# A wait for the convolution's evictions, split by PSUM bank ahead of the first projections

## The chip, the cores and the metric

The kernel runs on all 8 cores of one Trainium2 chip, each with two of the 16 images and no exchange between cores. The time is device microseconds of the slowest core. Engines go by the profile's names: PE (TensorE; PEld its weight loads), DVE (VectorE), ACT (ScalarE), POOL (GpSimd), SP (SyncE, which only issues transfers here).

## The reference, cut to what matters

```python
# layer 0: a dynamic depthwise 7x7 convolution, with its residual
x = x + depthwise_conv(gn(x), filters_from(gn(x)))         # (16, 512, 64, 64)
# layer 1: double attention, with its residual
xf = gn(x).reshape(b, 512, 4096)
A  = WA @ xf + bA                                           # 128 x 4096 per image
Bm = softmax(WB @ xf + bB, over the 128 rows)
Vm = softmax(WV @ xf + bV, over the 128 rows)
Z  = (A @ Bm.T) @ Vm
x  = x + WR @ Z + bR
```

gn is a group norm of 32 groups of 16 channels, over all pixels. The 512 channels are four tiles of 128, so each group lies within one tile, and a tile can be normalized once its own channels have been convolved and measured.

## The kernel before, in words

Each engine has an instruction stream of its own, written out by hand, and semaphores order them. All of it is done image by image (`image(i, more)` in each stream).

**Convolution.** The 512 channels go in 32 packs of 16 (`PACKS`). Per pack PE multiplies Toeplitz matrices that VectorE builds from the filters (line 1363) with the normalized image that SyncE fetches from DRAM (line 541), 72 matmuls (line 1659), into PSUM bank k % 4 (`B_RING`), and signals `pack_done`. So packs 28, 29, 30 and 31 end in banks 0, 1, 2 and 3. ScalarE evicts a pack with four activations (line 976), each counted in `ys_ready`, then issues its store to DRAM (line 980). From there the rows come back in image layout (lines 600 to 608 and 966, `fetch_y`, which waits for the stores), VectorE measures them (line 1173) and the four tiles' scales are formed one after the other: the mean and spread are averaged over groups by two small steps on PE (`average_mean`, lines 1517 and 1519; `average_spread`, line 1525), ScalarE takes the root (line 822), VectorE forms the scales (lines 1103 to 1114). Between packs ScalarE also normalizes the tiles that have their scales (line 826, called by `high`), in the order of `HIGHS_AT`: four activations follow pack 30's and pack 31's turn each.

**Split into halves.** A normalized piece of 512 pixels is stored as a float16 high half (ScalarE, line 843) and a float16 low half (line 1144 on VectorE, line 716 on GpSimd), counted in `lo_ready` (tiles 0 to 2) and `lo3_ready` (tile 3). GpSimd also writes full-precision normalized pieces (line 694).

**Projections.** The pixels go in 32 groups of 128 (`nt`). For each, the projection onto 384 rows (A, B, V) needs three matmuls per channel tile (high x high, high x low, low x high), all at line 1683 in `mix`. Much of this is done early, while tile 3 and then its scales are still under way:

1. `PREFILL` = 5 groups, tiles 0 and 1 (6 matmuls of 384 columns each), accumulate in banks 0 to 3 for nt 0 to 3 and in bank 6 for nt 4 (`qkv_bank`). Ahead of them stand the waits of lines 1702 to 1707: split weights, loaded weights, all evictions of the convolution, and ten low halves.
2. `PARTIAL` = 12 more groups (`partial(j)`, nt = 5 + j), tiles 0 and 1 again, with a bias matmul in front (line 1698): seven matmuls each, in banks 4 and 5 in turn. ScalarE evicts each (line 1001, `part_read`), and partial j waits for the eviction of partial j - 2. Ahead of the first of these evictions ScalarE's stream has the root of tile 2, the last fetches, and two `high` of tile 2, which wait for VectorE's scales (`norm_ready`); behind each of the first six evictions it has one more `high`.
3. Behind partial 7 the five groups of step 1 get tile 2 (15 matmuls). Behind partial 10 come `average_mean` and `average_spread` of tile 3.
4. The loop over all 32 groups (from line 1721) adds what is left, first waiting for tile 3's low halves, and VectorE, ScalarE and GpSimd make the softmaxes from it (lines 1440 to 1443, 1030, 724); `attend` (lines 1672 and 1676) lags four groups behind.

Then the attention's output is multiplied out (line 1761), added to the image (lines 1480 and 1487) and stored; with image 1 this goes side by side with the split of image 2.

`apart(eng)` only adds one to a semaphore that nobody waits for; it stands between two waits.

Of the kernel before, what the change touches and what calls it, by code (L numbers as in the profile page):

```python
# [48 lines left out]
PACK = CHUNK // PIX  # L49
PC = GC * PACK  # L50
PACKS = C // PC
# [51 lines left out]
PREFILL = NR + 1  # L103
# [60 lines left out]
def conv_attention_program(nc, x, KwT, Kb, c0T, c0b, lnw, lnb, c1T, c1b, w1T, b1, WRT, bR, out):  # L164
    with ExitStack() as ctx:
# [3 lines left out]
        def sem(name):  # L169
            return ctx.enter_context(nc.semaphore(name))  # L170
# [185 lines left out]
        ys_ready = sem("ys_ready")  # L356
# [18 lines left out]
        def apart(eng):  # L375

            eng.sem_inc(turnstile, 1)
# [1125 lines left out]
        def _(pe):  # L1503
# [63 lines left out]
            def image(i, more):  # L1567
# [111 lines left out]
                def mix(o, nt, tiles, fresh, last):  # L1679

                    for t in tiles:
                        for lo, wt in ((0, W1h), (0, W1l), (1, W1h)):
                            mm = pe.matmul(o, pixels(1, t, nt, lo), wt[:, t, :],  # L1683
                                           start=(fresh and t == tiles[0] and lo == 0 and wt is W1h),
                                           stop=(last and t == tiles[-1] and lo == 1))
                    return mm

                def qkv(nt):

                    return bank[qkv_bank(nt)][:, 0:QKV]  # L1690
# [10 lines left out]

                pe.wait_ge(w1_split, i + 1)
                pe.wait_ge(w1_in, (i + 1) * 32)
                pe.wait_ge(ys_ready, (i + 1) * PACKS * PACK)

                early_phases = (PREFILL - 1) // SH + 1
                pe.wait_ge(lo_ready, i * LAST + (CT - 3) * CHUNKS + early_phases)
                for nt in range(PREFILL):
                    mix(qkv(nt), nt, range(CT - 2), True, False)
                pe.wait_ge(b1_split, 1)  # L1710
                for j in range(PARTIAL):
# [68 lines left out]
            for i in range(B - 1):  # L1780
                image(i, True)
            image(B - 1, False)


# [47 lines left out]
```

## Time and profile before

| | |
|---|---|
| median of 3 runs (lowest to highest) | 810.86 us (807.07 to 811.05) |
| the profiled execution's own time | 813.35 us |
| its span on the slowest core, core 4 (fastest: core 0) | 811.6 us (795.3) |
| PE matmul busy; VectorE; ScalarE; GpSimd | 616.0 (76%); 528.8 (65%); 407.2 (50%); 211.2 us (26%) |
| mean granted TensorE clock, core 4 | 0.895 of 2.4 GHz |
| HBM traffic over the span | 175 GB/s |

Matmuls overlap, and a group's duration in the timeline runs from its first start to its last end. The idle time in brackets is that of the engine just before the group, with the instruction whose signal ended it. Times are from the span's start, on core 4 unless a core is named. The granted clock (PEclk) is a share of 2.4 GHz.

### The profile page before, as it was taken

How to read it: one execution, taken by the hardware profiler on the slowest of the kernel's cores; microseconds unless marked ns; L12 is line 12 of the kernel's file. 1: busy time of each engine (PE TensorE's matmuls, PEld its weight loads, DVE VectorE, ACT ScalarE, POOL GpSimd, SP SyncE). 2: the span in 40 equal slices, each digit the busy share in tenths (PEclk: the TensorE clock that was granted, in tenths of full speed). 3: DMA queues.
4: the chain of work that ended last, by engine and by line, in shares of the span. 5: the costliest groups of instructions: out<-in, count | busy, mean ns of one | idle time of the engine just before them, and what ended most of it. 6: DMA issues, size and time to landing. Idle time of an engine off the chain costs nothing.

```text
span 811.6 us, 19330 instructions; the slowest of 8 cores (795.3 to 811.6 us)
## 1 busy us (share of the span) xinstructions
PE 616.0 (76%) x7832; PEld 508.3 (63%) x7832; DVE 528.8 (65%) x1057; ACT 407.2 (50%) x891; POOL 211.2 (26%) x206
## 2 busy tenths in 40 slices
PE   0234763978978978699878687498979986789995
PEld 0234763978977974376634486498979984456641
DVE  4775764554747565689788775455666774495486
ACT  0767870322235667586676477033325566686500
POOL 2777050000001213542376511000001222363200
PEclk9966895998989998889999978599998998889998
DMA  8935114979998952076089894589999964000028
GB/s 269 318 138 234 54 46 130 235 164 244 242 225 216 219 161 75 0 240 229 1 237 294 246 360 155 162 227 235 265 272 232 221 168 130 1 2 1 1 117 297
DMA packets 147082, 143.37 MB, mean 177 GB/s; under 512 B 42416, under 2 KB 128944, under 8 KB 141744
## 3 DMA queue, kind: packets, MB, share of 16 engines
q1 hardware_dynamic: 104208, 109.89, 46.5%
q10 hardware_dynamic: 42784, 32.24, 15.8%
q8 instruction: 62, 1.02, 0.5%
q14 instruction: 28, 0.23, 0.1%
HBM read 81.27 MB, written 60.82 MB: 175 GB/s over the span
## 4 chain that ended last, share of the span: by engine, by line
PE 40%; DMA 20%; DVE 18%; ACT 10%; issue 4%; SPq 3%; ACTq 2%; POOL 1%; DVEq 0%; POOLq 0%
PE bank L1683 16%; PE bank L1659 14%; DMA convolved<-YS 6%; DMA XS<-normalized 5%; DMA TW<-convolved 4%; DVE N L1487 4%; PE bank L1582 3%; ACT YS L976 3%; SPq L554 2%; ACT N L826 2%; PE bank L1602 2%; DVE ST L1173 2%; PE bank L1672 2%; DVE N L1132 2%; ACTq L966 2%
## 5 line engine op out<-in xcount | busy, mean ns | idle before, releaser
L976 ACT ACTIVATE YS<-bank,VB 128x128 f32<-128x128 f32 x256 | 95.9, 454 | 179.5 <-PE bank L1659 117.2
L1659 PE MATMUL bank<-XS,TW 128*128 128x120 f16 (+1 forms) x2304 | 148.6, 231 | 46.0 <-DMA XS<-normalized 25.8
L1659 PEld LDWEIGHTS bank<-XS,TW 128*128 128x128 f16 x2304 | 144.2, 104 | 48.5 <-DMA XS<-normalized 27.3
L1683 PE MATMUL bank<-N 128*128 128x384 f16 x768 | 149.9, 345 | 19.2 <-ACT YS L976 12.1
L1659 PE MATMUL bank<-XS,VB 128*128 128x120 f16 (+1 forms) x2304 | 136.3, 221 | 7.4 <-DVE VB L1363 3.8
L1659 PEld LDWEIGHTS bank<-XS,VB 128*128 128x128 f16 x2304 | 131.9, 99 | 8.6 <-issue 5.3
L1683 PEld LDWEIGHTS bank<-N 128*128 128x128 f16 x768 | 78.7, 103 | 70.2 <-issue 23.2
L716 POOL TENSOR_TENSOR N<-N 128x512 f16<-128x512 f32 x20 | 23.8, 1192 | 321.6 <-ACT N L826 321.6
L1363 DVE COPY TW<-RAW 32x1536 f16<-32x1536 f16 x88 | 49.5, 563 | 70.2 <-PE bank L1659 56.4
L826 ACT ACTIVATE N<-X,NRM 128x512 f32<-128x512 f32 (+1 forms) x96 | 72.7, 804 | 38.5 <-DMA convolved<-YS 19.8
L1173 DVE BATCH_NORM_STATS2 ST<-X 128x6 f32<-128x512 f32 x128 | 80.3, 678 | 11.7 <-DMA X<-convolved 8.0
L1761 PE MATMUL bank<-VB,XS 128*128 128x512 f32 x128 | 62.8, 626 | 13.2 <-DVE RAW L1480 11.2
L1030 ACT ACTIVATE TW<-TW,NM 128x128 f32<-128x128 f32 x128 | 50.0, 391 | 32.2 <-DVE NM L1443 31.8
L1363 DVE COPY VB<-RAW 32x1536 f16<-32x1536 f16 x88 | 50.3, 571 | 20.6 <-PE bank L1659 15.1
L724 POOL TENSOR_SCALAR TW<-TW,RR 128x128 f32<-128x128 f32 x64 | 38.5, 601 | 73.8 <-DVE RR L1426 73.8
L1761 PEld LDWEIGHTS bank<-VB,XS 128*128 128x128 f32 x128 | 21.7, 193 | 49.6 <-DVE RAW L1480 26.6
L1582 PE MATMUL bank<-IDh,N 128*128 128x128 f16 x512 | 43.0, 234 | 3.0 <-DVE TW L1150 1.4
L863 ACT ACTIVATE XS<-bank 128x1024 f16<-128x1024 f16 x32 | 32.5, 1022 | 25.3 <-PE bank L1582 25.3
L1602 PE MATMUL bank<-TW,XS 128*128 128x98 f16 (+1 forms) x512 | 30.3, 203 | 7.8 <-DVE TW L1262 4.9
L1582 PEld LDWEIGHTS bank<-IDh,N 128*128 128x128 f16 x512 | 33.6, 106 | 3.7 <-issue 1.5
L1440 DVE SCALAR_TENSOR_TENSOR TW<-bank,B 128x384 f32<-128x384 f32 x40 | 21.9, 548 | 18.7 <-PE bank L1683 18.4
L1672 PE MATMUL bank<-TW 128*128 128x128 f32 x128 | 26.2, 290 | 9.9 <-ACT TW L1013 9.5
(166 smaller groups left out, 947.4 us busy)
## 6 DMA issues: line engine op xcount, KB each, us to landing
XS<-normalized SPq DMA_DIRECT2D x64, 288.0 KB, 5.6
X<-x SPq DMA_DIRECT2D x16, 1024.0 KB, 15.8
convolved<-YS ACTq DMA_DIRECT2D x64, 256.0 KB, 4.9
X<-convolved ACTq DMA_DIRECT2D x56, 256.0 KB, 6.9
RAW<-filters SPq DMA_DIRECT2D x160, 60.0 KB, 4.7
normalized<-N SPq DMA_DIRECT2D x4, 2304.0 KB, 8.8
normalized<-N SPq DMA_DIRECT2D x8, 1152.0 KB, 16.3
out<-RAW SPq DMA_DIRECT2D x16, 512.0 KB, 5.5
```

What stands on the lines that cost most here:

```text
L724: pool.tensor_scalar(AE[:, s, 2 * MID:], AE[:, s, 2 * MID:], RR[:, s, 1:2], None, ALU.mult).then_inc(v_scaled, 1)
L826: return act.activation(o, x, ACT.Identity, scale=NRM[:, 0, t:t + 1], bias=NRM[:, 1, t:t + 1])
L976: act.activation(YS[:, s, at], bank[k % B_RING][:, at], ACT.Identity, scale=SCM[:, n:n + 1], bias=MCM[:, n:n + 1]).then_inc(ys_ready, 1)
L1030: act.activation(AE[:, s, at], TB[:, s, at], ACT.Exp, bias=NM[:, s, m:m + 1], accum_out=SS[:, s, m:m + 1]).then_inc(exp_done, 1)
L1173: v.bn_stats(ST[:, t, k, :], X[:, t, k * CHUNK:(k + 1) * CHUNK]).then_inc(stats, 1)
L1363: v.tensor_copy(bass.AP(into, g * PHASES * tp + t_at + g * SH, [[tp, PHASES], [TOEP, PACK], [ROWS * GC * SH, 2 * FB], [GC * SH, ROWS], [1, ...
L1582: mm = pe.transpose(half[T_BANK[nt % NR]][:, a:a + P], pixels(0, t, nt, lo), IDh[:, :])
L1602: mm = pe.matmul(bank[4][:, t * 2 * KK:t * 2 * KK + n], XT[:, nt % NR, a:a + P], EX[:, nt, :, :].rearrange("p h k -> p (h k)")[:, 0:n], st ...
L1659: mm = pe.matmul(o, lhs, rhs, start=(n == 0 and wl == 0 and xl == 0), stop=(n == len(blocks) - 1 and wl == 1))
L1672: pe.matmul(bank[4][:, 0:MID], AE[:, s, 0:MID], AE[:, s, MID:2 * MID], start=(nt == 0), stop=(nt == NT - 1)).then_inc(gd_done, 1)
L1683: mm = pe.matmul(o, pixels(1, t, nt, lo), wt[:, t, :], start=(fresh and t == tiles[0] and lo == 0 and wt is W1h), stop=(last and t == tile ...
L1761: pe.matmul(bank[O_BANK[k % 4]][:, :], GT[:, t * P:(t + 1) * P], V[:, j * CHUNK:(j + 1) * CHUNK], start=True, stop=True).then_inc(o_done, 1)
```

## The change

The projections of step 1 come in the order bank 6, 0, 1, 2, 3. Ahead of them the wait is for the evictions of packs 0 to 30; the wait for pack 31's stands directly in front of group 3, whose bank pack 31 has used. Each group's own matmuls, and everything behind them, are as before.

```diff
                 pe.wait_ge(w1_split, i + 1)
                 pe.wait_ge(w1_in, (i + 1) * 32)
-                pe.wait_ge(ys_ready, (i + 1) * PACKS * PACK)
+                pe.wait_ge(ys_ready, i * PACKS * PACK + (PACKS - 1) * PACK)
 
                 early_phases = (PREFILL - 1) // SH + 1
                 pe.wait_ge(lo_ready, i * LAST + (CT - 3) * CHUNKS + early_phases)
-                for nt in range(PREFILL):
+                for nt in (4, 0, 1, 2, 3):
+                    if nt == 3:
+                        apart(pe)
+                        pe.wait_ge(ys_ready, (i + 1) * PACKS * PACK)
                     mix(qkv(nt), nt, range(CT - 2), True, False)
```

## Rows read from the trace of the kernel before

**Rows 1.** The page's costliest groups: the projection matmuls; busy, mean ns | idle before, releaser

```profile
L1683 PE MATMUL bank<-N 128*128 128x384 f16 x768 | 149.9, 345 | 19.2 <-ACT YS L976 12.1
```

**Rows 2.** What PE waited for: us in total, times, longest

```profile
PE bank L1683 <- ACT YS L976: 12.1, 2, 6.1
```

**Rows 3.** Timeline around the wait, image 1: start, duration, engine, line, count [idle before]

```profile
297.39 4.20 PE L1659 MATMUL bank<-XS,VB 128*128 128x128 f16 x72 [0.87 <-DVE VB L1363]
...
298.40 1.48 ACT L976 ACTIVATE YS<-bank,VB 128x128 f32<-128x128 f32 x4
...
303.17 2.93 ACT L826 ACTIVATE N<-X,NRM 128x512 f32<-128x512 f32 x4 [3.30 <-DMA convolved<-YS]
...
306.01 1.48 ACT L976 ACTIVATE YS<-bank,VB 128x128 f32<-128x128 f32 x4
...
307.74 7.49 PE L1683 MATMUL bank<-N 128*128 128x384 f16 x30 [5.97 <-ACT YS L976]
```

**Rows 4.** Timeline, image 1: tile 2's first normalizations and the partial projections

```profile
312.35 1.52 ACT L826 ACTIVATE N<-X,NRM 128x512 f16<-128x512 f32 x2 [1.32 <-DVEq L1116]
...
315.06 0.33 PE L1698 MATMUL bank<-B1P,SEL 128*128 128x384 f16 x1
...
316.40 0.49 ACT L1001 ACTIVATE RAW<-bank 128x384 f32<-128x384 f32 x1 [2.53 <-PE bank L1683]
...
316.79 0.80 ACT L826 ACTIVATE N<-X,NRM 128x512 f16<-128x512 f32 x1
...
317.34 0.33 PE L1698 MATMUL bank<-B1P,SEL 128*128 128x384 f16 x1
...
317.54 0.49 ACT L1001 ACTIVATE RAW<-bank 128x384 f32<-128x384 f32 x1
```

**Rows 5.** Timeline, image 1: the average of tile 3's mean, and tile 3's first projections

```profile
330.01 0.28 PE L1517 MATMUL bank<-MV,GM 128*128 128x1 f32 x2
...
330.55 0.16 DVE L1087 TENSOR_SCALAR NS<-bank 128x1 f32<-128x1 f32 x1 [7.64 <-PE bank L1519]
...
336.19 4.29 PE L1683 MATMUL bank<-N 128*128 128x384 f16 x15 [3.56 <-DVE N L1144]
```

**Rows 6.** Timeline, image 2: the same places

```profile
679.52 7.62 PE L1683 MATMUL bank<-N 128*128 128x384 f16 x30 [6.12 <-ACT YS L976]
...
683.89 1.52 ACT L826 ACTIVATE N<-X,NRM 128x512 f16<-128x512 f32 x2 [1.06 <-DVEq L1116]
...
689.25 0.33 PE L1698 MATMUL bank<-B1P,SEL 128*128 128x384 f16 x1
```

**Rows 7.** Timeline, image 1: the last of GpSimd's ten low halves

```profile
293.74 1.16 POOL L716 TENSOR_TENSOR N<-N 128x512 f16<-128x512 f32 x1 [0.25 <-ACT N L826]
```

**Rows 8.** Stretches of image 1: length, busy of PE, PEld, DVE, ACT, POOL; clock, DMA, GB/s

```profile
305.90:312.70 6.80, 4.96 (x16) 2.34 (x17) 1.93 (x7) 4.96 (x11) 0.33 (x1) 0.50 0.45 120
312.70:330.00 17.30, 17.30 (x107) 10.42 (x106) 8.51 (x14) 9.95 (x18) 6.88 (x7) 1.00 0.06 21
336.60:340.00 3.40, 3.40 (x13) 1.57 (x12) 3.37 (x7) 2.39 (x6) 3.40 (x3) 0.51 0.00 0
343.50:350.20 6.70, 6.04 (x22) 4.20 (x23) 5.95 (x15) 6.70 (x26) 4.41 (x6) 0.50 0.01 2
```

**Rows 9.** Timelines of core 3 (image 1) and core 0 (image 2): the same 30 matmuls

```profile
301.19 6.38 PE L1683 MATMUL bank<-N 128*128 128x384 f16 x30 [6.26 <-ACT YS L976]
...
662.49 7.97 PE L1683 MATMUL bank<-N 128*128 128x384 f16 x30 [6.12 <-ACT YS L976]
```

**Rows 10.** Core 2: a pack's matmuls after an idle, and the stretch behind it

```profile
539.56 4.21 PE L1659 MATMUL bank<-XS,TW 128*128 128x128 f16 x72 [3.08 <-DMA XS<-normalized]
...
539.50:546.00 6.50, 6.44 (x115) 6.44 (x116) 2.02 (x4) 1.51 (x4) 0.00 (x0) 1.00 0.80 196
```

**Rows 11.** Timeline, image 1: the first attention product

```profile
344.16 0.77 PE L1672 MATMUL bank<-TW 128*128 128x128 f32 x2 [3.68 <-ACT TW L1013]
```

## The prediction

> **What bounds the kernel now.** I read the page's costliest groups first, then the list of waits, then the timeline around the wait, then clocks. The projection matmuls (line 1683) sat idle 12.1 us behind ScalarE's evictions of the convolution (line 976) [rows 1], and TensorE's own list of waits says that these are two waits, the longest 6.1 us [rows 2]: one per image. That is the wait which the change loosens.
>
> The timeline shows what the wait consists of [rows 3]. Pack 31's 72 matmuls run from 297.39 to 301.59. ScalarE evicted pack 30 by 299.88 (298.40 + 1.48). Then it waited 3.30 us for stored rows, did four normalizations at 303.17, and evicted pack 31 only from 306.01 to 307.49. The first 30 projections begin at 307.74, after 5.97 us of idle, so TensorE was free at 301.77. Only the projection that goes into pack 31's bank needs that eviction; packs 28 to 30 are out.
>
> Is TensorE on the path afterwards? Yes, for a while. ScalarE waits 2.53 us for the first partial projection before its eviction at 316.40 [rows 4]. After eleven such partials (the tile-2 projections are between them) TensorE averages the last tile's mean at 330.01, and VectorE has then been idle for 7.64 us waiting for just this [rows 5]. The scales, the lows of the last tile and the projections at 336.19 hang on that average, and so does all that follows. Image 2 has the same order, 371.8 us later [rows 6].
>
> **The change, part by part.** No instruction of work is added or removed: the same 30 matmuls run, bank 6 first, then banks 0, 1, 2, and bank 3 last. A semaphore increment and a second wait are added per image. I cost them at 0.1 us at most; they stand in front of the wait for pack 31, which hides them.
>
> Could another wait end last at the new place? The tenth low half, which the new first projection needs, comes from GpSimd at 293.74 + 1.16 = 294.90 [rows 7], 6.9 us before TensorE is free. The weights are split in pack 20. So nothing else holds the start.
>
> Step 1, the 24 early matmuls. Seven matmuls in a row at full clock take 1.14 us (two partials, 315.06 to 317.34, take 2.28) [rows 4], so 0.163 us each: 24 take 3.9 us, from 301.77 to about 305.7. They lie wholly in the old idle time.
>
> Step 2, the last six. They still wait for pack 31 until 307.74, then 0.98 us. Partials 0 and 1 follow, 2.28 us, and end at 311.0. Formerly partial 2 started at 317.34.
>
> Step 3, what is late next. Partial 2 takes the bank of partial 0, and ScalarE evicts partial 0 only after two normalizations of tile 2, which wait for VectorE's scales (312.35 + 1.52 = 313.87) [rows 4]. Neither depends on TensorE. So the eviction runs from 313.85 to 314.34, and with the 0.25 us that lay between an eviction's end and the matmul behind it (307.49 to 307.74) [rows 3], partial 2 starts at 314.59 instead of 317.34: 2.75 us earlier, not 6. In image 2: 683.89 + 1.52, eviction until 685.88, start at 686.13 instead of 689.25, so 3.12 us [rows 4, 6]. Behind that ScalarE's beat (eviction 0.39 and normalization 0.75 from start to start, 1.14) equals TensorE's 1.14, so the lead is kept up to the average. Together **5.87 us** at equal clocks.
>
> Step 4, the clock, which takes part of it back. The old 30 matmuls took 7.49 us, where 30 x 0.163 is 4.9: the granted clock was 0.50 (the 1.2 GHz level) from 305.9 to 312.7 and 1.00 (2.4 GHz) behind that [rows 8]. That fall came after 5.97 us of idle. Now TensorE idles twice: 2.0 us (305.7 to 307.7), and 3.6 us (311.0 to 314.6) in front of partial 2. After the trace's 3.56 us idle in front of the tile-3 projections [rows 5] the clock was 0.51 for 3.4 us [rows 8]. At half clock TensorE does 3.4 us of work in place of 1.7, and in this stretch TensorE leads, so the loss is 1.7 us per image. The ends: nothing lost (below), and 2.5 us, half of the 5.0 us that the old start ran at half clock (307.7 to 312.7) [rows 3, 8]. I take 1.7 since the 3.56 us idle is nearest to the 3.6 us to come.
>
> The Trainium skill, page "TensorE: Matmul & The Clock Gate", section "Why this matters for your kernels", speaks against a new pause of this kind: it wants bursts of matmuls kept together, since an engine that has paused starts again at half clock. By it the pause in front of partial 2 costs such a stretch each time, and the sum is about 2.5; were it not so here, the sum would be 5.87.
>
> **The sum:** 2.75 - 1.70 = 1.05 and 3.12 - 1.70 = 1.42, in all 2.47 us, say 2.5. The profiled execution took 813.35 us (span 811.6), so it would take 810.9. It lies 2.5 above the median of the three runs, 810.86; the same edit against that median gives **808.4**.
>
> The other cores have the same shape. The old start took 6.38 us on core 3 and 7.97 us on core 0 in image 2 [rows 9], against 7.49 here, only from where the clock rose. So the gain before the clock's loss differs by -1.1 to +0.5 us per image, and the loss by where the next fall comes.
>
> **The rivals.**
> Full gain. The clock doesn't fall in the new pause, or falls in the 2.0 us one and is back before partial 2. For it: core 2 idled 3.08 us between two packs, and its clock stayed at 1.00 for the next 6.5 us [rows 10]. Against: the new pause is longer than that, and both pauses here of 3.56 and 3.68 us were followed by a clock of 0.51 and 0.50 [rows 5, 8, 11]. Time: 810.86 - 5.87 = 805.0.
>
> Nothing or little is kept. Either another wait holds TensorE at the new place (excluded but for what the trace doesn't record, [rows 7] being the nearest), giving 810.9, or the first image's gain is given back in the stage of outputs that waits for transfers, and only image 2's 1.42 us is kept: 809.4. Against the second: those transfers are started by steps that move up with TensorE.
>
> Slower, by the clock. After the 3.68 us idle in front of the first attention product [rows 11] the clock was 0.50 for 6.7 us [rows 8]. If the new pause in front of partial 2 brings that, the loss is 3.35 us per image, against a gain of as little as 2.75 - 1.11 = 1.64 where the old start was as quick as core 3's. That is 1.7 us slower per image, 3.4 in all: 814.3. It decides from a stretch of half clock over twice the gain, 3.3 us on such a core and 5.5 us on core 4. Against: behind the first product the engine paused again and again, whereas partials 2 to 7 run without a break.
>
> **How the numbers follow.** Forecast (clock falls, net 0.9 to 4 us) 0.50; full gain 0.22; little or nothing 0.18; slower 0.10. A measurement of this kernel can tell about 0.5%, 4.05 us, from no change. Faster by more than that: nearly all of the full gain, and the tail of the forecast, 0.27. Slower by more: half of the slower case, whose 3.4 us lie close to that bound, and a little for scatter, 0.06. The rest, 0.67, lies within. The range reaches down to the full gain, with 0.4 us for the cores' differences (804.6), and up to half of the slower case (812.4).
>
> **What would show it.** The first 24 projections start about 0.2 us behind pack 31 and take 3.9 us; six follow at the eviction's end; partial 2 starts some 2.2 us after ScalarE's first tile-2 normalization (was 5.0). If the clock behind it is 0.5 for about 3.4 us, step 4 holds; if it is 1.0, the full gain comes. The prediction is wrong if partial 2 starts early and the average of the mean comes less than 0.5 us earlier against that normalization (was 17.66 us after it), or over 2.5 us earlier.

## The result and the profile after

The change makes the kernel a little faster: 806.33 us (20 runs, 802.71 to 812.01) against 809.86 us for the kernel before on the same chips, a ratio of 0.9957 with a 95% interval of 0.9937 to 0.9977. That is 3.5 us, with 1.9 to 5.1 us inside the interval. The profiled execution took 804.54 us, its span is 802.8 us on core 0 (fastest: core 5, 792.7), and the mean granted clock there 0.901.

The costliest groups of the kernel after (busy, mean ns | idle before, releasers) and PE's list of waits (us in total, times, longest):

```profile
L1683 PE MATMUL bank<-N 128*128 128x384 f16 x768 | 146.7, 339 | 10.9 <-DVE N L1144 7.1 <-ACT YS L976 3.7
L1698 PE MATMUL bank<-B1P,SEL 128*128 128x384 f16 x24 | 8.2, 342 | 4.7 <-ACT RAW L1001 4.7
```

```profile
PE bank L1698 <- ACT RAW L1001: 4.7, 2, 3.2
PE bank L1683 <- ACT YS L976: 3.7, 2, 2.3
```

The wait for the eviction has shrunk from 12.1 us [rows 1, 2] to 3.7, and a wait has come that the list of before didn't have: 4.7 us in front of line 1698, for ScalarE's eviction of a partial projection. The timeline of core 0 shows both, first image 1:

```profile
294.63 4.06 PE L1683 MATMUL bank<-N 128*128 128x384 f16 x24
...
299.43 1.48 ACT L976 ACTIVATE YS<-bank,VB 128x128 f32<-128x128 f32 x4
...
300.96 1.28 PE L1683 MATMUL bank<-N 128*128 128x384 f16 x6 [2.27 <-ACT YS L976]
...
305.55 1.52 ACT L826 ACTIVATE N<-X,NRM 128x512 f16<-128x512 f32 x2 [1.09 <-DVEq L1116]
...
306.97 0.47 ACT L1001 ACTIVATE RAW<-bank 128x384 f32<-128x384 f32 x1
...
307.59 0.32 PE L1698 MATMUL bank<-B1P,SEL 128*128 128x384 f16 x1 [1.52 <-ACT RAW L1001]
...
320.26 0.28 PE L1517 MATMUL bank<-MV,GM 128*128 128x1 f32 x2
```

Then its image 2, the same places:

```profile
667.00 4.06 PE L1683 MATMUL bank<-N 128*128 128x384 f16 x24
...
672.52 1.15 PE L1683 MATMUL bank<-N 128*128 128x384 f16 x6 [1.46 <-ACT YS L976]
...
677.10 1.52 ACT L826 ACTIVATE N<-X,NRM 128x512 f16<-128x512 f32 x2 [1.06 <-DVEq L1116]
...
679.13 0.32 PE L1698 MATMUL bank<-B1P,SEL 128*128 128x384 f16 x1 [3.19 <-ACT RAW L1001]
```

The 24 projections run at once, partial 2 starts 2.04 us behind the first tile-2 normalization (307.59 - 305.55) where it was 4.99 us (317.34 - 312.35) [rows 4], and the average of the mean comes 14.71 us behind it (320.26) where it was 17.66 [rows 4, 5]. Here nothing is lost to the clock. Core 1 in image 1 is the other case:

```profile
298.52 1.15 PE L1683 MATMUL bank<-N 128*128 128x384 f16 x6 [2.49 <-ACT YS L976]
...
305.13 0.48 PE L1698 MATMUL bank<-B1P,SEL 128*128 128x384 f16 x1 [3.18 <-ACT RAW L1001]
...
307.32 0.52 PE L1698 MATMUL bank<-B1P,SEL 128*128 128x384 f16 x1
...
309.56 0.52 PE L1698 MATMUL bank<-B1P,SEL 128*128 128x384 f16 x1
```

Partial 3 starts 2.19 us behind partial 2, and partial 4 2.24 us behind that, in place of 1.14 [rows 4]. The granted clock (third number from the end of each row) of the two cores:

```profile
core 0: us, PE busy (x) PEld busy (x) DVE busy (x) ACT busy (x) POOL busy (x), PEclk, DMA share, GB/s
302.30:306.00 3.70, 3.70 (x14) 1.63 (x12) 1.11 (x6) 2.61 (x5) 0.20 (x1) 0.60 0.30 95
306.00:320.00 14.00, 12.48 (x78) 7.51 (x78) 8.55 (x14) 9.44 (x18) 7.01 (x7) 1.00 0.06 23
675.90:679.10 3.20, 0.05 (x1) 0.00 (x0) 2.09 (x7) 2.13 (x6) 1.73 (x1) 1.00 0.46 157
679.10:691.00 11.90, 11.87 (x74) 7.16 (x75) 7.56 (x12) 7.52 (x15) 5.48 (x7) 1.00 0.01 3
```

```profile
305.80:311.80 6.00, 6.00 (x23) 2.88 (x22) 5.95 (x10) 3.55 (x7) 4.00 (x5) 0.57 0.01 3
311.80:321.00 9.20, 9.20 (x60) 5.71 (x58) 1.06 (x2) 4.18 (x9) 0.77 (x1) 1.00 0.00 0
```

On core 1 the clock is near half for 6 us just where TensorE sets the pace. On core 0 it is down in image 1 only between the two pauses (302.3 to 306.0), where partials 0 and 1 have time, and in image 2 not at all.

To compare kernels I take, for each of the 8 cores and both images, the start of partial 2 and of the average of tile 3's mean, both behind the end of VectorE's scales of tile 2 (line 1114 in the kernel before), and the time at half clock between the two. Means of 16:

```
kernel                partial 2   at half clock   average   ratio of times (95% interval)
before                  4.95          0.00         17.62    1
changed                 2.20          3.02         16.35    0.9957 (0.9937 to 0.9977)
changed, again          2.46          2.55         16.38    0.9953 (0.9929 to 0.9978)
```

So partial 2 comes 2.75 us earlier per image, the average only 1.27 us. Between them lie 1.5 us, half of the 3.02 us at half clock. Of the 16 cases of the changed kernel's profile, 12 have such a stretch behind partial 2: 2.8 to 3.4 us in eight of them, 5.0 to 5.9 us in four. The profile alone already ties the loss to the clock. In the four cases without a stretch the average comes at 14.80 to 14.83 us; in the four with 3.41 us it comes at 16.48, half of 3.41 later.

### The profile page after: what moved, and what is told of

It reads as the page before. It is cut to its first block, busy times and chain, and to the rows that moved or that the text cites. A ratio compares the mean times of both kernels' runs of the same rounds, so it can differ in the third digit from the quotient of the medians.

```text
span 802.8 us, 19332 instructions; the slowest of 8 cores (792.7 to 802.8 us)
## 1 busy us (share of the span) xinstructions
PE 609.4 (76%) x7832; PEld 504.7 (63%) x7832; DVE 531.5 (66%) x1057; ACT 407.0 (51%) x891; POOL 209.9 (26%) x206
## 4 chain that ended last, share of the span: by engine, by line
PE 38%; DVE 20%; DMA 18%; ACT 10%; issue 5%; SPq 4%; ACTq 2%; POOL 1%; DVEq 0%; POOLq 0%
PE bank L1683 14%; PE bank L1659 13%; DMA XS<-normalized 7%; DMA convolved<-YS 4%; SPq L554 4%; DMA TW<-convolved 4%; DVE N L1487 4%; PE bank L1582 3%; ACT N L826 3%; ACT YS L976 3%; DVE TW L1363 2%; PE bank L1602 2%; DVE N L1132 2%; DVE RAW L1480 2%; DVE ST L1173 2%
## 5 line engine op out<-in xcount | busy, mean ns | idle before, releaser
L1683 PE MATMUL bank<-N 128*128 128x384 f16 x768 | 146.7, 339 | 10.9 <-DVE N L1144 7.1
L1764 PE MATMUL bank<-VB,XS 128*128 128x512 f32 x128 | 62.3, 625 | 15.3 <-DVE RAW L1480 13.3
```

Of the source, the lines that this page charges most:

```text
L1683: mm = pe.matmul(o, pixels(1, t, nt, lo), wt[:, t, :], start=(fresh and t == tiles[0] and lo == 0 and wt is W1h), stop=(last and t == tile ...
L1764: pe.matmul(bank[O_BANK[k % 4]][:, :], GT[:, t * P:(t + 1) * P], V[:, j * CHUNK:(j + 1) * CHUNK], start=True, stop=True).then_inc(o_done, 1)
```

## The experiments

**The order alone.** The old wait, the new order of groups:

```diff
-                for nt in range(PREFILL):
+                for nt in (4, 0, 1, 2, 3):
```

> The order of banks 6, 0, 1, 2, 3 with the old wait for all evictions in front. Both theories: nothing happens, 0 us against before (within 0.3%), the 30 projections in one run, and the average of tile 3's mean 17.5 us behind ScalarE's first tile-2 normalization, as before (mean of cores and images; 16.2 with the change). A time over 2 us shorter would mean that the order itself gave the gain.

Measured: ratio 1.0006 (0.9975 to 1.0037); partial 2 at 5.18, average at 17.85 us. The order by itself does nothing.

**Matmuls of no use in the new pause.** They write to bank 7 once the last reader of it is done, and nobody reads them:

```diff
                 def partial(j):
...
+                    if j == 2:
+                        fill(18)
                     if j >= 2:
...
+                def fill(count):
+                    pe.wait_ge(var_ready, 8 + 6 * i)
+                    apart(pe)
+                    for _ in range(count):
+                        pe.matmul(bank[7][:, 0:QKV], IDh[:, :], W1h[:, 0, :], start=True, stop=True)
```

> The changed kernel, plus 18 matmuls of no use (384 columns into bank 7, results never read) in the pause in front of partial 2, 2.9 us at full clock, in a pause of 3.3 to 3.6 us. My theory (the change brings partial 2 some 2.8 us forward per image and loses 1.5 us of it because the clock falls to half behind the new pause): the clock stays at 1.00 behind partial 2 on nearly all cores, the average comes 14.7 us behind the first tile-2 normalization on all cores instead of 16.2, and the time is about 3 us under the changed kernel's, 803.5. Rival (the clock is of no account; what is missing from 5.6 us is given back in later stages): no faster than the changed kernel, 806.3 or more, for the added work.

Measured: 0.9937 (0.9908 to 0.9966), 5.1 us faster than before. In none of 16 cases is the clock at half behind partial 2, and the average comes at 15.06 us. More work on TensorE, and 1.3 us per image less than with the change.

**Half as many**, `fill(9)`:

> The changed kernel with 9 matmuls of no use in the pause in front of partial 2, in place of 18: 1.5 us, so about 1.9 us of pause is left. If it is idle time at a stretch that brings the clock down, the clock stays at 1.00 behind partial 2 on nearly all cores, as with 18, and the average comes 15.0 us behind the scales: 5 us faster than before. If the added matmuls of the earlier run helped in another way, half of them give half, and the average comes at 15.7 us.

Measured: 0.9930 (0.9894 to 0.9966), average at 15.37 us, 3 of 16 cases at half clock behind partial 2, for 3.4 us each; without these three the mean is 14.84 us. So it isn't the amount of added work. In two of the three ScalarE's first eviction came over 1.4 us late, and so the pause was long again.

**The same fill with the old wait.** The kernel before, and in the old idle time:

```diff
                 pe.wait_ge(w1_in, (i + 1) * 32)
+                fill(32)
                 pe.wait_ge(ys_ready, (i + 1) * PACKS * PACK)
```

> The kernel before, with its old wait, plus 32 matmuls of no use in that idle time (5.2 us of 6; bank 7, results never read). TensorE's own work still starts at pack 31's eviction. My theory has a strong consequence: at full clock the 30 projections take 4.9 us instead of 7, partial 0 is done when ScalarE is ready for it, and no second pause follows; the average comes 15.2 to 15.4 us behind the first tile-2 normalization (17.5 before, 16.2 with the change), so this is about 4.4 us faster than before and at least as fast as the changed kernel, without the change. Rival (the 6 us of idle time were the cost, as the list of waits has it): no change against before, 0 us.

Measured: 0.9934 (0.9907 to 0.9961), 5.4 us faster than before, without the change. Image 2 of core 0:

```profile
664.09 5.05 PE L1683 MATMUL bank<-N 128*128 128x384 f16 x30
...
668.67 1.52 ACT L826 ACTIVATE N<-X,NRM 128x512 f16<-128x512 f32 x2 [1.07 <-DVEq L1116]
...
670.32 0.49 ACT L1001 ACTIVATE RAW<-bank 128x384 f32<-128x384 f32 x1
...
671.25 0.33 PE L1698 MATMUL bank<-B1P,SEL 128*128 128x384 f16 x1
```

The 30 projections start where they always did, behind the eviction, but take 5.05 us in place of 7.97 on this core [rows 9]. Partial 0 is then out almost when ScalarE comes for it, and no second pause follows: partial 2 starts 2.58 us behind the normalization (5.36 before on core 4) [rows 6]. The average comes at 15.4 us in image 2, which is 15.3 behind the normalization, as expected, and at 16.4 in image 1, where ScalarE started late (last section); the mean is 15.91. This is the experiment that says most. The cold start behind the 6 us of idle time had cost 1.71 us per image (17.62 to 15.91), more than the idle time itself, for which 0.85 us are left (15.91 to the 15.06 above).

**The old order with the new wait.** The changed kernel, but

```diff
-                for nt in (4, 0, 1, 2, 3):
+                for nt in range(PREFILL):
```

so that 18 matmuls go ahead of the second wait and 12 behind it.

> The changed kernel with the groups in their old order 0, 1, 2, 3, 4: 18 matmuls ahead of the second wait, 12 behind it. So the first pause is 3.0 us and the one in front of partial 2 about 2.3 us (the changed kernel: 2.0 and 3.3). My theory: partial 2 starts where it starts with the change (2.2 us behind tile 2's scales), and the clock falls either behind the first pause, where it costs nothing on the path, or in some cases behind the second; the average comes 15 to 16.4 us behind the scales (16.35 with the change), so as fast as the changed kernel or up to 2.5 us faster: bank 6 first is not what brings the gain. Rival (the bank that comes first matters, since more matmuls are early): 1 to 2 us slower than the changed kernel.

> The changed kernel with groups in the order 0, 1, 2, wait, 3, 4, once more, beside the changed kernel. My theory: its two pauses are both under 3.1 us, the clock is not at half behind partial 2 in any core or image, the average comes 14.8 us behind the scales. In place of 16.4 that is 1.5 us per image, 3 us less than the changed kernel. Rival (the clock's half stretches are as costly in front of partial 2 as behind it): no difference from the changed kernel.

> The changed kernel once more, on the same chip as the next three. The average of tile 3's mean 16.4 us behind tile 2's scales, with the clock at half behind partial 2 in some two thirds of cores and images; 3.5 us faster than before.

Measured: 0.9943 (0.9911 to 0.9974), and on the chip of the changed kernel's second run 0.9925 (0.9903 to 0.9948) beside its 0.9953 (0.9929 to 0.9978). These intervals overlap, so the times alone don't settle which is faster. The traces do for this stage: the average comes at 14.84 and 14.88 us, against 16.35 and 16.38, and none of 32 cases is at half clock behind partial 2, where the changed kernel has 12 of 16 and then 10 of 16. Core 0 in image 1:

```profile
296.29 2.12 PE L1683 MATMUL bank<-N 128*128 128x384 f16 x12 [3.22 <-ACT YS L976]
...
302.91 0.32 PE L1698 MATMUL bank<-B1P,SEL 128*128 128x384 f16 x1 [2.23 <-ACT RAW L1001]
```

The six matmuls left behind the wait take 1 us from the second pause (2.23 us; 3.18 and 3.19 above) and give it to the first. There the clock fell in 17 of the 32 cases, and it cost next to nothing (0.45 us in the worst of them), since partials 0 and 1 have time. Partial 2 starts at 2.17 and 2.21 us, as with the change (2.20): ScalarE's first eviction, not the number of early projections, sets it.

**ScalarE's order.** In the changed kernel, evictions 0 and 1 ahead of the first two normalizations of tile 2:

```diff
-                for m in range(2 * CHUNKS, 2 * CHUNKS + 2):
-                    high(i, m)
                 for j in range(PARTIAL):
...
-                    if j < CHUNKS - 2:
-                        high(i, 2 * CHUNKS + 2 + j)
+                    if j == 1:
+                        high(i, 2 * CHUNKS)
+                        high(i, 2 * CHUNKS + 1)
+                    if 2 <= j < CHUNKS:
+                        high(i, 2 * CHUNKS + j)
```

> The changed kernel, with ScalarE's first two normalizations of tile 2 moved behind its evictions of partials 0 and 1 (the later ones behind partials 2 to 7). My theory: partials 2 and 3 run at once, the pause moves in front of partial 4 and shrinks to about 1.3 us, too short for the clock to fall, and the average comes 2.3 us earlier still: about 12.4 us behind the first tile-2 normalization. That is 3.8 us per image less than the changed kernel, 7.6 in all, to 798.8. Rivals: VectorE's scale chain or the low halves bound the stage once the average is that early (average at 14 us or later, 803), or the stages behind give the gain back (806).

Measured: 0.9882 (0.9835 to 0.9929), 9.6 us faster than before; partial 2 at 0.49, average at 13.36 us. The chain of core 0, image 1 (lines moved by one or two):

```profile
304.17 0.16 DVE L1115 SCALAR_TENSOR_TENSOR NRM<-NS,NRM 128x1 f32<-128x1 f32 x1
...
304.51 0.87 ACT L999 ACTIVATE RAW<-bank 128x384 f32<-128x384 f32 x2 [1.15 <-issue]
...
305.14 0.32 PE L1699 MATMUL bank<-B1P,SEL 128*128 128x384 f16 x1 [1.86 <-ACT RAW L999]
...
305.26 1.51 ACT L826 ACTIVATE N<-X,NRM 128x512 f16<-128x512 f32 x2
```

The average was expected at 12.4 us behind the normalization, 12.5 behind the scales, and came 0.9 us later. The pause lies in front of partial 2 still (1.86 us here), and not of partial 4. In image 1 ScalarE's first eviction came late by some 0.4 to 0.9 us (its idle time is put to "issue", 1.15 us here; last section), in 5 of 16 cases partials 0 and 1 ran at half clock, which is on the path now, and in one more the clock fell behind partial 2 after all. Of the 3.0 us gained over the change, 1.7 us are partial 2's earlier start (2.20 to 0.49). Most of the rest is the clock: 0.21 us at half behind partial 2 in the mean, in place of 3.02.

**ScalarE's order in the kernel before**, with the old wait:

> The kernel before with ScalarE's new order alone: evictions of partials 0 and 1 in front of the first two normalizations of tile 2. My theory: without the early start partial 0 ends only about 4 us behind the scales, so ScalarE waits for it, and the normalizations come 2.5 us later instead of the evictions earlier; the average doesn't move (17.6 us behind the scales): 0 us against before, up to 2 us slower. Rival (ScalarE's order is a gain by itself, and made up all that the earlier run of it showed): average 15 us or less behind the scales, 5 us faster than before.

Measured: 1.0022 (0.9987 to 1.0058), average at 17.99 us. The new order of ScalarE pays only behind the early start; alone it is worth nothing.

**Both orders**: groups 0, 1, 2, wait, 3, 4, and ScalarE's.

> Groups in the order 0, 1, 2, wait, 3, 4, and ScalarE's evictions of partials 0 and 1 ahead of the first two normalizations of tile 2. ScalarE is free for partial 0 about 0.5 us ahead of the scales and partial 1 ends at about 0.2 us ahead, so no pause of 1 us or more is left: average 13.2 us behind the scales, 8 to 9 us faster than before. If the gains of the two orders were independent it would be 11.8 us behind them and 11 us faster than before.

Measured: 0.9914 (0.9880 to 0.9947), average at 14.38 us, a full 1.0 us later than with bank 6 first. My expectation missed. The first pause is about 3 us again, the clock fell behind it in 10 of 16 cases, and now partial 0 is on the path. Image 2, where ScalarE is in time, shows it cleanly: the average at 12.78 us in the two cases without a fall, at 14.1 to 15.6 in the six with one. The same fall that was free above costs here. In image 1 ScalarE's late start adds to it.

**The averages earlier.** Changed kernel with ScalarE's order, and

```diff
-TILE2_PART, MEAN_PART, SPREAD_PART = 7, 10, 10
+TILE2_PART, MEAN_PART, SPREAD_PART = 7, 7, 7
```

> The kernel with the change and ScalarE's new order, and in addition the two averages of tile 3 in TensorE's stream behind the tile-2 projections that follow partial 7, ahead of partials 8 to 10, which then run while VectorE and ScalarE form tile 3's scales. If TensorE's order bounds the stage up to there, as my theory has it, the average comes about 3.4 us earlier, some 10 us behind tile 2's scales, with VectorE's measures of tile 3 ready at 9.4 us; the pause in front of tile 3's projections is filled, so 2 to 3.4 us per image are gained on top: 4 to 7 us less than with ScalarE's new order alone, some 14 us less than before. If TensorE no longer bounds it, as much as before that step.

Measured: 0.9899 (0.9862 to 0.9936), no faster than without (0.9882 on another chip, intervals overlapping), where 4 to 7 us were expected. The average does come 3.15 us earlier (10.21 us), tile 3's first projections 1.13 us (18.41 from 19.54). Core 0, image 1:

```profile
315.63 0.16 DVE L1115 SCALAR_TENSOR_TENSOR NRM<-NS,NRM 128x1 f32<-128x1 f32 x1
...
318.05 0.49 ACT L999 ACTIVATE XS<-bank 128x384 f32<-128x384 f32 x1 [0.65 <-PE bank L1684]
...
318.43 2.92 ACT L826 ACTIVATE N<-X,NRM 128x512 f16<-128x512 f32 x4
```

The scales of tile 3 are there at 315.8, but ScalarE evicts all partials first and normalizes from 318.43.

**The same with ScalarE's three normalizations ahead of evictions 10 and 11**, on top of both orders:

```diff
-                for m in range(LAST, LAST + AHEAD):
-                    high(i, m)
+                    if j == 9:
+                        for m in range(LAST, LAST + AHEAD):
+                            high(i, m)
```

> The last one, with the averages of tile 3 ahead of partials 8 to 10, and ScalarE's first three normalizations of tile 3 moved up in front of its evictions of partials 10 and 11. With the averages alone moved, the average came 3.15 us earlier but tile 3's first projections only 1.1 us, since ScalarE did all its evictions first. If that order was what gave the gain back, tile 3's first projections come 2 us or more earlier than in the last kernel (19.5 us behind tile 2's scales there), and it is 4 us faster than that one. If the loss lay in VectorE's or GpSimd's work behind the scales, it comes out the same or slower.

Measured: 0.9863 (0.9837 to 0.9890), 11.1 us faster than before and by the ratios 4.1 us faster than "both orders" on the same chip, where 4 were expected. It is the lowest ratio of all, though its interval overlaps those of "both orders" and of the kernel with ScalarE's order and bank 6 first. Tile 3's first projections come at 16.79 us, against 20.56 in "both orders" (I had named 19.5, which is the figure of the kernel with ScalarE's order and bank 6 first) and 23.80 before. From the average to tile 3's first projections it is 6.2 us in "both orders", 8.2 with the averages early and ScalarE's order as it was there, and 6.4 here: ScalarE's order was what had given the gain back.

## Why the prediction came out

**The time.** 808.4 was forecast against a median of 810.86, 2.5 us less; 3.5 us (1.9 to 5.1) were measured, of which the stage explains 2.5 (twice 1.27). The likeliest case, no change beyond 0.5%, was the one that came.

**Steps 1 and 2** hold: 24 projections in the old idle time, in 4.06 us, six behind the eviction.

**Step 3** holds: partial 2 was to start 2.75 and 3.12 us earlier on core 4; the mean of cores and images is 2.75. It starts 2.04 us behind the normalization, not 2.24: the eviction starts 0.1 us earlier (1.42 us behind the normalization), and TensorE follows its end after 0.15 us (307.44 to 307.59), not 0.25. ScalarE's normalizations, not TensorE, now set it: with them behind two evictions the average comes 3.0 us earlier per image, and without the change this order gives nothing.

**Step 4** holds in its sum and not in its detail. I had a stretch of 3.4 us every time. There was none in 4 of 16 cases, and in the other 12 it averaged 4.0 us (3.02 x 16 / 12). The loss, 1.5 us per image, is near my 1.7, and that is partly luck: stretches that didn't come and stretches of 5 us and more balance each other. Against ScalarE's normalization the average came 1.31 us earlier (17.50 to 16.19), inside the 0.5 to 2.5 us that I had named. That it is the clock is shown: with the pause filled, with either number of matmuls, or cut to 2.2 us by the order of groups, the loss goes.

**What the working had wrong.** It started from the 12.1 us of waiting as the cost that the change goes for, and step 3 called its 5.87 us a gain "at equal clocks". They aren't equal: the old partial 2, from which the 2.75 and 3.12 us are counted, came behind projections at half clock, the new one behind projections at full clock. So the cold start of step 4 is in step 3 as well, as a gain. The old wait with matmuls of no use in it was as fast as the changed kernel or faster (0.9934 against 0.9957, intervals overlapping; average 0.44 us per image earlier). With the clock kept up in both, moving the wait is worth 0.85 us per image in the mean (15.91 to 15.06), and 0.4 us in image 2, where ScalarE is in time; the rest of what it can bring is the cold start of 30 projections, 7.49 us in place of 4.9, and the change carried part of that cold start over to partial 2. (A small slip besides: half of the slower case is 812.6, not the 812.4 of the range.)

**The rivals.** The full gain came in single cases, as core 0 above in both images, but not in the mean. That little is kept is out: its two times stand for a gain of 0 and of 1.4 us, and the interval begins at 1.9. Both images' averages come earlier, image 1's by 0.9 us and image 2's by 1.6, and from image 2's average to the end of the span it is 111.0 us where it was 110.6, so at most some 0.4 us was given back there. The slower case came in single cases: four of the eight averages of image 1 lie 17.62 to 18.23 us behind the scales, where the mean before was 17.62, among them core 1's with its stretch of 6 us. It came on no core in both images.

The Trainium skill, page "TensorE: Matmul & The Clock Gate", section "Why this matters for your kernels", warns against pauses between bursts of matmuls, since the engine goes back to half clock. The trace agrees in the mean: of the 14 cases whose pause in front of partial 2 was over 3 us (3.17 to 4.13), 12 had the half clock behind it, and two hadn't.

## What to carry to other kernels

When a list of waits shows TensorE idle, look at the clock of the matmuls behind the wait before moving the wait. Fill the pause with matmuls that nobody reads and time it: that tells the cost of the idle time from the cost of the cold start. If a pause can't be avoided, leave it where the work behind it has slack; and when one engine is freed early, look at what the next one in the chain does first: here ScalarE's new order took the ratio from 0.9957 to 0.9882 on top of the change, more than the change itself had given, and nothing without it.

## What I had not expected of the hardware

The length of a pause alone doesn't decide on the clock. After 3.19 us (core 0, image 2) it stayed at 1.00, after 3.18 us (core 1, image 1) it was 0.57 for 6 us, and after 2.27 us (core 0, image 1) it was 0.60 for 3.7 us.

ScalarE sometimes starts late, mostly in image 1, and a list of waits puts this to "issue", which names no reason. The timeline with the sequencer's rows (ACTq) has it. Core 0 with the old wait filled, image 1:

```profile
298.95 0.37 ACTq L980 DMA_DIRECT2D convolved<-YS  x1
...
302.27 0.19 ACT L822 ACTIVATE NS<-NS 128x1 f32<-128x1 f32 x1
...
303.25 2.20 ACTq L966 DMA_DIRECT2D X<-convolved  x2
...
305.50 1.52 ACT L826 ACTIVATE N<-X,NRM 128x512 f16<-128x512 f32 x2 [3.03 <-issue]
```

The scales were there at 303.43. But ahead of the normalization ScalarE's own stream has two fetches (line 966). They wait for the store of pack 31, which was issued at 298.95 and landed 4.2 us later, and issuing them took 1.48 + 0.68 us. In image 2 of the same kernel the store landed after 2.3 us, the fetches took 0.72 + 0.78 us and were out at 667.99, 0.6 us ahead of the scales, and the idle time was 1.07 us. On all 8 cores of this kernel the average of image 1 is 0.6 to 1.4 us later than that of image 2. The added matmuls aren't needed for it: in the changed kernel's second run ScalarE begins 0.6 to 2.3 us behind the scales in image 1 on four cores, and 0.1 on the others. Why the store lands so late there stays open.
